# A decoder layer on eight cores: fillers and bias row of the first product, order of ScalarE's copies, and the pieces of the cross-attention loop dealt out anew

## The diff under test

The two bias fillers, two fillers behind the query-key product and three behind the transposes go; eleven instead of five stand ahead of the product, and its bias row is added last instead of first. On ScalarE the high parts of the weights go ahead of the qT copy and the two copies of the self values. On VectorE the low part of the first half chunk goes ahead of the router's steps. The first pieces' products are issued in another order around the self scores and the masks. In the loop the pieces stand between a cycle's scores and its weighing, `LATE` and `ORDER` deal them out differently, and two steps of VectorE move to other cycles. The bank that the router's product and the self values use changes too.

```diff
--- before.py
+++ after.py
@@ -52,20 +52,20 @@
 WP = 4
 HC = CH // 2
 BEFORE = 18
-LATE = (1, 1, 2, 2, 1, 1, 2, 2, 1, 1, 2, 2)
+LATE = (2, 1, 2, 1, 2, 1, 1, 1, 2, 2, 2, 1)
 
 
 DOWN_MAGNITUDES = (0, 1, 1, 2)
 FIRST_LATE = 3
-LOWS = {4: 2, 5: 6}
+LOWS = {4: 2, 5: 4}
 SUMS_AT = 3
-TERNARY_AT = (4, 5, 5, 6, 6, 9, 9, 10)
+TERNARY_AT = (5, 5, 6, 6, 7, 9, 9, 10)
 FINISH_AT = (7, 8)
 LATE_ROWS_AT = 3
 GAIN_AT = 8
 
 
-WARM_FIRST, WARM_BIAS, WARM_ROPE, WARM_TURN, WARM_OUT, WARM_NORM = 5, 2, 2, 3, 3, 23
+WARM_FIRST, WARM_OUT, WARM_NORM = 11, 3, 23
 SCALE = float(HD) ** -0.5
 CLIP = 50.0
 EXP_MAX = float(np.exp(np.float64(CLIP)))
@@ -189,7 +189,7 @@
 
             oT = rcos[:, 0:D].rearrange("p (k n) -> p k n", k=KD)
             x1T = qkr[:, 0:D].rearrange("p (k n) -> p k n", k=KD)
-            er = W[1][0:SLOT, 0:SLOT]
+            er = A[0][0:SLOT, 0:SLOT]
             sg = [early(f"sg{i}", [SLOT, SEQ + 4]) for i in range(3)]
             m8 = early("m8", [SLOT, 8])
             negm = early("negm", [SLOT, SEQ], BF16)
@@ -361,7 +361,9 @@
 
 
         VALUES = range(2, PIECES)
-        ORDER = [(n, r) for n in range(CHUNKS) for r in ((*VALUES, 0, 1) if n < 2 else (0, 1, *VALUES))]
+        ORDER = [(n, r) for n in range(3) for r in ((*VALUES, 0, 1) if n < 2 else (0, 1, *VALUES))]
+        ORDER += [(3, 0), (3, 2), (3, 1), (3, 3), (3, 4), (4, 0), (3, 5), (4, 2), (4, 1), (5, 0), (5, 1),
+                  *((4, r) for r in VALUES[1:]), *((5, r) for r in VALUES)]
         RINGS = [i % RING if i < BEFORE else i % 2 for i in range(len(ORDER))]
 
         def between(c):
@@ -454,21 +456,19 @@
         def _(te):
             def queries_keys():
 
+                te.wait_ge(first_in, 16)
+                for k in range(KD):
+                    te.matmul(S[2][:, 0:384], xTt[:, k, :], w1[:, k, :], start=k == 0, stop=False)
                 te.wait_ge(set_ones, 1)
                 te.wait_ge(brow_in, 16)
-                te.matmul(S[2][:, 0:384], ones[0:1, :], brow[0:1, 0:384], start=True, stop=False)
-                keep_warm(A[1], WARM_BIAS)
-                te.wait_ge(first_in, 16)
-                for k in range(KD):
-                    mm = te.matmul(S[2][:, 0:384], xTt[:, k, :], w1[:, k, :], start=False, stop=k == KD - 1)
-                mm.then_inc(qk_ready, 1)
+                te.matmul(S[2][:, 0:384], ones[0:1, :], brow[0:1, 0:384], start=False, stop=True).then_inc(qk_ready, 1)
 
             def route():
 
                 te.wait_ge(consts_in, 16)
                 for b in range(B):
                     for k in range(KD):
-                        mm = te.matmul(W[0][32 * b:32 * b + 32, 0:SLOT], w1r[:, k, :],
+                        mm = te.matmul(A[0][32 * b:32 * b + 32, 0:SLOT], w1r[:, k, :],
                                        xTt[:, k, SLOT * b:SLOT * b + SLOT], start=k == 0, stop=k == KD - 1)
                 mm.then_inc(route_ready, 1)
 
@@ -516,7 +516,7 @@
                 for b in range(B):
                     for k in range(KD + 1):
                         for j in range(2):
-                            o = A[0][SLOT * j:SLOT * j + SLOT, 128 * b:128 * b + 128]
+                            o = A[1][SLOT * j:SLOT * j + SLOT, 128 * b:128 * b + 128]
                             if k < KD:
                                 te.matmul(o, xTt[:, k, SLOT * b:SLOT * b + SLOT], wv1[:, k, :], start=k == 0, stop=False)
                             else:
@@ -700,21 +700,21 @@
                     te.matmul(bank[:, 0:512], warm_w[:, :], spread(warm_w[:, :], 1, 4), start=True, stop=True)
 
             te.wait_ge(set_warm, 1)
-            keep_warm(A[1], WARM_FIRST)
+            keep_warm(S[0], WARM_FIRST)
 
             queries_keys()
-            keep_warm(A[1], WARM_ROPE)
             route()
             self_values()
             turn_queries_keys()
-            keep_warm(A[1], WARM_TURN)
+            parts(0, 2, (0,))
             self_scores()
+            te.wait_ge(sig_steps, 2)
+            parts(2, 3, (0,))
+            parts(0, 3, (1,))
+            parts(0, 3, (2,))
             te.wait_ge(vbd_ready, 2)
-            te.wait_ge(sig_steps, 2)
-            parts(0, 4, (0,))
-            parts(0, 4, (1,))
+            parts(3, 4, range(3))
             masks()
-            parts(0, 4, (2,))
             parts(4, 6, range(3))
             parts(6, 8, (0,))
             turn_exponentials()
@@ -732,10 +732,10 @@
             pieces(15, BEFORE)
             for c in range(CYCLES):
                 scores(c)
+                pieces(*between(c))
                 if c > 0:
                     weigh(2 * c - 2)
                     weigh(2 * c - 1)
-                pieces(*between(c))
                 if c == SUMS_AT:
 
                     bank_free(3)
@@ -799,7 +799,7 @@
                 se.wait_ge(set_zero, 4)
                 se.wait_ge(v1_ready, 1)
                 se.copy(vbd[rows_j, :, :, HD * j:HD * j + HD].rearrange("p b g d -> p (b g) d"),
-                        A[0][rows_j, 0:D].rearrange("p (h d) -> p h d", d=HD)).then_inc(vbd_ready, 1)
+                        A[1][rows_j, 0:D].rearrange("p (h d) -> p h d", d=HD)).then_inc(vbd_ready, 1)
 
             def take_piece(i):
 
@@ -854,19 +854,18 @@
             se.activation(table[:, :], neg_half[:, :], ACT.Exp)
             se.wait_ge(set_cols, 1)
             se.wait_ge(route_ready, 1)
-            se.activation(er, W[0][0:SLOT, 0:SLOT], ACT.Exp, bias=nbr[0:SLOT, :], scale=-1.0).then_inc(er_ready, 1)
-            for j in range(2):
-                self_values(j)
+            se.activation(er, er, ACT.Exp, bias=nbr[0:SLOT, :], scale=-1.0).then_inc(er_ready, 1)
+            split_weights(0)
             se.wait_ge(qT_ready, 1)
             se.copy(qT[:, :, :].rearrange("p j n -> p (j n)"), S[0][:, 0:256]).then_inc(qT_copied, 1)
-            split_weights(0)
             se.wait_ge(half_in[1], 16)
             se.copy(chi[:, 0, 1, :, :], c0_raw[1]).then_inc(chi0_ready[1], 1)
             split_weights(1)
+            for j in range(2):
+                self_values(j)
             split_high(1)
-            take_pieces(0, 2)
+            take_pieces(0, 4)
             self_exponentials(0)
-            take_pieces(2, 4)
             self_exponentials(1)
             take_pieces(4, 6)
             for h, copied in enumerate((pTa_copied, pTb_copied)):
@@ -1059,12 +1058,12 @@
             ve.tensor_tensor(kbd[:, :, :, :],
                              spread(S[1][:, 0:128].rearrange("p (b k) -> p b k", b=B)[:, :, 0:SEQ], 2, 2),
                              spread(spread(d2, 1, B), 3, SEQ), ALU.mult).then_inc(kbd_ready, 1)
+            ve.wait_ge(chi0_ready[0], 1)
+            ve.tensor_tensor(clo[:, 0, 0, :, :], c0_raw[0], chi[:, 0, 0, :, :].bitcast(F32), ALU.subtract)\
+              .then_inc(clo0_ready[0], 1)
             ve.wait_ge(set_zero, 3)
             for part in range(1, 6):
                 route(part)
-            ve.wait_ge(chi0_ready[0], 1)
-            ve.tensor_tensor(clo[:, 0, 0, :, :], c0_raw[0], chi[:, 0, 0, :, :].bitcast(F32), ALU.subtract)\
-              .then_inc(clo0_ready[0], 1)
 
             for j in range(2):
                 ve.wait_ge(s1_ready, 1)
```

## What the kernel has to compute

```python
x = layernorm(x + self_attention(x))        # 56 tokens, 16 query heads, 8 KV heads, rope, top-28 keys by a router
x = layernorm(x + cross_attention(x, ctx))  # ctx: 1500 tokens a batch item, masked
x = layernorm(x + ffn(x))                   # rmsnorm, int8-like activations, ternary weights, silu

# self_attention
q, k, v = x @ Wq + bq, x @ Wk + bk, x @ Wv + bv ; q, k = rope(q), rope(k)
mask = top_k(sigmoid(x @ Wr + br))          # per head
out = softmax(where(mask, q k^T / 4, -inf)) @ v @ Wo + bo
# cross_attention
q, k, v = x @ Wq.T + bq, ctx @ Wk.T + bk, ctx @ Wv.T + bv
p = softmax(where(attend, clip(q k^T / 4, -50, 50), -50)) ; delta = rs * (p @ v @ Wo.T + bo)
out = layernorm(delta) * ln_gamma + ln_beta
```

## The kernel as it stood

| | |
|---|---|
| median of 3 runs | 102.8 us (102.79 to 102.85) |
| the profiled execution | 102.78 us |
| its span, slowest core (3) | 101.0 us |
| spans of the cores | 99.9 to 101.0 us |
| TensorE busy | 91.8 us (91%) |
| VectorE, ScalarE, GpSimd busy | 62.8, 56.9, 19.5 us |
| chain that ended last, by engine | PE 74%, issue 10%, ACT 6%, POOL 4%, DVE 3% |

### Profiler output for the unedited kernel

How to read it: one execution, slowest core, us unless ns; L and a number is a source line. 1 busy time by engine, 2 the same in 40 slices (tenths; PEclk the granted TensorE clock), 3 DMA queues, 4 the chain that set the end, 5 groups by cost and what they waited for, 6 DMA issues and landing times.

```text
span 101.0 us, 3683 instructions; the slowest of 8 cores (99.9 to 101.0 us)
## 1 busy us (share of the span) xinstructions
PE 91.8 (91%) x1615; PEld 70.7 (70%) x1615; DVE 62.8 (62%) x153; ACT 56.9 (56%) x99; POOL 19.5 (19%) x25
## 2 busy tenths in 40 slices
PE   5999999999999997999999999999699899987900
PEld 2253668899887985889997799988499774435800
DVE  5106384982452605478748899988787555877661
ACT  4000293888467969866966886886666920017300
POOL 7982049340028300000000000000000000260020
PEclk9999999999999999999999999999999999999996
DMA  3979999999970000000000000000000000000001
GB/s 80 289 192 292 298 324 315 340 289 335 248 245 16 0 0 0 6 10 0 6 0 6 0 6 6 0 6 0 6 6 0 0 6 0 0 0 6 0 0 45
DMA packets 2879, 8.54 MB, mean 85 GB/s; under 512 B 447, under 2 KB 1071, under 8 KB 2608
## 3 DMA queue, kind: packets, MB, share of 16 engines
q1 hardware_dynamic: 2792, 8.25, 27.1%
q10 hardware_dynamic: 72, 0.06, 0.2%
HBM read 8.20 MB, written 0.11 MB: 82 GB/s over the span
## 4 chain that ended last, share of the span: by engine, by line
PE 74%; issue 10%; ACT 6%; POOL 4%; DVE 3%; POOLq 1%; DVEq 0%; ACTq 0%
PE SC L617 13%; PE SC L653 13%; PE SC L622 12%; PE A L676 10%; PE A L700 4%; PE A L622 4%; ACT P L849 3%; PE A L617 3%; PE SC L463 3%; POOL small L968 2%; PE SC L459 2%; PE A L521 1%; POOL wv_lo L933 1%; PE A L694 1%; PE A L688 1%
## 5 line engine op out<-in xcount | busy, mean ns | idle before, releaser
L849 ACT ACTIVATE P<-SC,mbias,mscale 125x896 f32<-125x896 f32 (+1 forms) x25 | 25.3, 1066 | 8.2 <-PE SC L653 8.2
L1155 DVE TENSOR_SCALAR P<-P 125x896 f32<-125x896 f32 (+1 forms) x25 | 15.1, 608 | 11.9 <-ACT P L849 11.8
L653 PE MATMUL SC<-qbd,kst 32*125 32x112 f32 x384 | 13.7, 279 | 1.5 <-ACT kst L811 0.8
L653 PEld LDWEIGHTS SC<-qbd,kst 32*125 32x125 f32 x384 | 11.6, 183 | 4.5 <-ACT P L849 1.9
L968 POOL TENSOR_TENSOR small<-small,neg_half 128x1 f32<-128x1 f32 x4 | 2.2, 554 | 60.2 <-DVE small L1219 52.5
L676 PE MATMUL A<-P,v 125*32 125x56 f32 x768 | 12.2, 214 | 0.3 <-ACT v L814 0.3
L676 PEld LDWEIGHTS A<-P,v 125*32 125x32 f32 x768 | 10.4, 110 | 1.6 <-issue 0.4
L811 ACT ACTIVATE kst<-SC,consts_sb 128x500 f32<-128x500 f32 x10 | 6.7, 678 | 2.9 <-PE SC L617 2.9
L814 ACT COPY v<-SC 125x256 f32<-125x256 f32 x18 | 6.4, 371 | 3.1 <-PE SC L622 2.8
L622 PE MATMUL SC<-wv_hi,chi 128*125 128x256 f32 x36 | 7.5, 300 | 0.0
L979 DVE TENSOR_TENSOR clo<-craw,chi 128x1000 fp32r<-128x1000 f32 x5 | 6.0, 1193 | 2.4 <-ACT chi L825 2.4
(11 more groups left out here) (198 smaller groups left out, 151.1 us busy)
## 6 DMA issues: line engine op xcount, KB each, us to landing
craw<-in_ctx_in SPq DMA_DIRECT2D x5, 500.0 KB, 9.9
up_raw<-in_w_up SPq DMA_DIRECT2D x1, 1024.0 KB, 13.1
down_raw<-in_w_down SPq DMA_DIRECT2D x1, 1024.0 KB, 14.1
rl<-in_rows_late SPq DMA_DIRECT2D x1, 640.0 KB, 9.7
first_sb<-in_first SPq DMA_DIRECT2D x1, 512.0 KB, 3.9
wo<-in_w_o SPq DMA_DIRECT2D x2, 256.0 KB, 10.0
half<-in_values SPq DMA_DIRECT2D x1, 506.0 KB, 7.7
wk_raw<-in_w_k SPq DMA_DIRECT2D x1, 256.0 KB, 8.7
```

Source lines behind the costliest of these rows:

```text
L653: mm = te.matmul(S[rg][0:CT, n:n + PAIR], kst[b][rows_g, r, CT * (i + h):CT * (i + h) + CT], qbd[rows_g, b, r, :, :], start=h == r == 0, s ...
L849: se.activation(o[:, g, :], S4[0:CT, g, n:n + HQ], ACT.Exp, bias=mbias[:, t:t + 1], scale=mscale[:, t:t + 1]).then_inc(p2_exp, 1)
L1155: ve.tensor_scalar(part, part, EXP_MAX, EXP_MIN, ALU.min, ALU.max).then_inc(p2_clip, 1)
```

## Timing with the edit

Change in run time: -3.3%.

The changed kernel takes 99.5 us (99.43 to 99.52) against 102.82 us: ratio 0.9672, 95% interval 0.9653 to 0.9691, or 3.3 us less.

The account below looks back on a forecast made before the run. The prediction took TensorE's own queue to set the order up to the first cross scores, slow at the start. It summed 102.8 - 2.3 (start) - 1.4 (loop) = 99.1 us, range 98.2 to 100.6.

Parts of the forecast that it names:

- The start, forecast 2.3 us: Up to the first cross scores: K pieces start at 15.6 instead of 18.11 us, minus 2.5 us, of which 2.3 counted.
- product and bias row done at 7.8 us instead of 8.5: Behind eleven fillers lasting until about 5.8 us: query-key product 1.3 us and bias row 0.65 us, at the fast rate.
- The limit that was forecast next: Start, GpSimd: the second low half, 1.83 us long, ends near 13.9 us and becomes the new limit.
- 15.6 was forecast: Start: piece 3 and the masks follow the second low half until 15.6 us, where the K pieces then start.
- The loop, forecast 1.4 us: In the loop: filled exponentials wait, earlier K pieces and one V piece less in the last cycle give 1.4 us in all.
- The first term, 0.8 us: Loop: K pieces of the last chunk, made two cycles earlier, remove the 0.8 us wait for kst.
- The second term, counted at about 0.6 us: Last cycle: one V piece (0.8 us) less makes the filled 0.7 us exponentials wait pay; the exponentials then set the end.
- the 0.3 us wait for v: Last cycle: having one V piece less was also to end this 0.3 us wait.
- The strongest way to the other side: TensorE still slow after eleven fillers, product and bias end at 9.7 us, new waits on clips and banks: 103.2 us; slower 0.04.

## Review

### Why the prediction was right, and where it missed

**The main cause.** The kernel went from 102.82 to 99.5 us, mostly because TensorE's queue up to the first cross scores has less in it, runs at the fast rate earlier, and still has almost no wait. The changed start alone, with the old loop, took 2.5 us off (ratio 0.9755); the changed loop alone took 1.0 us off (0.9901). In the medians of the cores, product and bias row are done 0.3 us earlier, the stretch from there to the transposes of q and k is 0.8 us shorter, and the one from the transposes to the first K pieces 1.2 us; 0.3 us of this is lost again before the first cross scores. ScalarE's new order is what allows the fillers to go: with everything changed except that ScalarE again copied the self values and qT ahead of making wv_hi, the high part of V's weights, the kernel took 102.7 us (ratio 0.998), so the gain was gone. Here are the transposes (L481) and what followed in that run, TensorE on its slowest core (start us, us, engine, line, op; in brackets the idle time before and what ended it):

```profile
10.98 0.27 PE L481 MATMUL SC<-consts_sb,qkr 128*128 128x128 f32 x1
12.70 0.71 PE L622 MATMUL SC<-wv_hi,chi 128*125 128x256 f32 x4 [1.44 <-ACT wv_hi L794]
...
14.76 1.05 PE L622 MATMUL SC<-wv_lo,chi 128*125 128x256 f32 x4
```

in the changed kernel:

```profile
10.35 0.27 PE L481 MATMUL SC<-consts_sb,qkr 128*128 128x128 f32 x1
10.88 0.71 PE L622 MATMUL SC<-wv_hi,chi 128*125 128x256 f32 x4 [0.26 <-POOL chi L939]
...
12.43 0.63 PE L622 MATMUL SC<-wv_lo,chi 128*125 128x256 f32 x4
```

and in the kernel before:

```profile
12.43 0.81 PE L700 MATMUL A<-warm_w 128*128 128x512 bf16 x3
13.42 0.64 PE L492 MATMUL SC<-kbd,qT 32*64 32x112 f32 x32 [0.18 <-ACT qT L861]
14.03 0.70 PE L622 MATMUL SC<-wv_hi,chi 128*125 128x256 f32 x4
```

The same four products take 1.05 us in the first and 0.63 us in the second: after the 1.44 us of standing still the granted clock was 0.50 from 14.0 to 16.8 us. The K pieces came 4.9 us behind the transposes in the changed kernel; with ScalarE's old order they came 6.35 us behind them on the three cores where the clock held, and 7.8 to 7.9 us on the five where it fell. In the old kernel wv_hi stood behind the same copies, but three fillers ran ahead of the self scores there, the wait was 0.18 us and the granted clock stayed at 1.00; the changed kernel has real work in that place and no hole. The prediction had priced this order by its durations alone and named no loss of clock. The Trainium skill's "TensorE: Matmul & The Clock Gate", section "What's actually happening", says that "the default state is throttled, and activity releases the throttle"; the traces agree in both directions, with 0.44 us for the first fillers and 0.22 us later, and with the clock of 0.50 behind the hole.

**The total.** Forecast 99.1 us with a range of 98.2 to 100.6; measured 99.5 us. Forecast 3.7 us less, measured 3.3.

**The start, forecast 2.3 us: right in size, not in its steps.** The first cross scores start 2.16 us earlier on the slowest core, 1.87 us in the median. Forecast was a product wholly at the fast rate behind eleven fillers, product and bias row done at 7.8 us instead of 8.5. The rate was there for the whole product on five cores; on three it rose only during it (1.67 to 1.86 us instead of 1.3), the bias row took 0.84 us instead of 0.65, and both ended at 7.9 us on the slowest core and at 8.1 to 8.6 us elsewhere. The second part of the gain was larger than the two fillers in it: in the old kernel the slow rate lasted beyond the product on most cores, so that the transposes began 2.6 to 3.6 us behind it, and now they begin 2.2 us behind the bias row on all eight. The limit that was forecast next, the second low half on GpSimd near 13.9 us, was one on the slowest core only: it ended there at 13.75 us, and TensorE waited 0.13 us. On the other seven it ended at 13.0 to 13.5 us, before TensorE came to it, and TensorE's own queue set the time. The K pieces came at 15.2 to 15.8 us where 15.6 was forecast, so on those seven cores the number was met by another path than the forecast one, which is luck. On the slowest core the transfer of V's weights and the first half chunk landed only at 10.1 us, and TensorE waited for it; there a still earlier product would have bought nothing.

**What the fillers do.** The forecast counted them as an earlier product on every core. With five fillers, the bias row and two more ahead of the product again, the kernel was 0.7 us slower (ratio 0.9745 against 0.9679), with intervals that overlap a little. Over all executions behind these ratios the median core was 0.5 us and the last core 0.7 us later; in the two profiled ones it was 0.1 and 0.7 us. The fillers taken out are worth as much or more: two behind the product and three behind the transposes put back cost 0.9 us.

**The loop, forecast 1.4 us: too much by 0.4 to 0.5.** The forecast summed 0.8 us for K pieces made earlier and most of the 0.8 us of the V piece moved from the last cycle to the first. The loop alone gave 1.0 us, and the two traces give 0.49 us up to the last scores and 0.39 us behind them on the slowest core. Two terms were mis-sized. The first term, 0.8 us, measured 0.49. The wait for kst (the K pieces copied by ScalarE) did go, and so did the 0.7 us wait behind the first scores, but the piece put there takes 0.7 us itself, so that the first cycle is as long as before (3.4 us). Of the 0.8 us, 0.1 us came back because the K piece of chunk 4 now stands in the cycle after its low part is made and takes 1.67 us in the chain instead of 1.57; its last weights waited for that low part:

```profile
46.79 0.30 PEld L617 LDWEIGHTS SC<-clo,wk_hi 128*128 128x128 f32 x2 [0.26 <-DVE clo L978]
46.80 0.71 PE L617 MATMUL SC<-clo,wk_hi 128*128 128x500 f32 x2
```

Another 0.2 us is the product over the weights' sums, which takes 0.32 us in the chain instead of 0.12.

The second term, counted at about 0.6 us, measured 0.39. The forecast said that the 0.3 us wait for v ahead of the last weighing would end with it; it is still there. The last V piece's copy stands behind the last exponentials in ScalarE's queue, as before. The last weighing waits for that copy, so in the chain it starts 3.87 us behind the last scores in both kernels; what is gained is only that a single tile instead of two is left to weigh from there (0.82 us against 1.21 us in the chain):

```profile
75.04 2.33 ACT L849 ACTIVATE P<-SC,mbias,mscale 125x896 f32<-125x896 f32 x3 [0.98 <-PE SC L653]
...
77.25 0.38 ACT L814 COPY v<-SC 125x256 f32<-125x256 f32 x1
...
77.77 0.82 PE L676 MATMUL A<-P,v 125*32 125x56 f32 x32 [0.32 <-ACT v L814]
```

**The strongest way to the other side** was a start that gains nothing because TensorE is still slow, plus new waits in the loop, for 103.2 us. TensorE was indeed slow for all eleven fillers on five cores, but the rate rose before the product was done, and the new wait in the loop cost 0.1 us.

**What stays open.** The changes to VectorE's order and to the order of the first pieces were not tried alone. ScalarE's old order was not tried with the three fillers behind the transposes put back, so that these fillers kept the old kernel's clock up is argued from its trace, not shown by a run. Why the clock fell on five cores and not on cores 2, 6 and 7 behind the same wait isn't shown; nor is the cause of the one execution of 465 us.

### What to carry to other kernels

Before fillers are taken out of TensorE's queue, look for the hole they cover: fill it with real work by moving up what that work waits for, here one 0.6 us copy on ScalarE, and the fillers can go. With the fillers out and that copy left where it was, the hole cost 1.5 us and, on most cores, the slow rate behind it 1.5 us more. A gain on the product of the first microseconds is to be read on all cores, since the moment of the rate's rise differs from core to core and the slowest core is the time. When a piece is moved out of the last cycle, check whose copy the last consumer waits for: moving work in TensorE's queue doesn't shorten a wait that hangs on ScalarE's.

### What the runs showed of the hardware that was not expected

- A standstill of 1.4 us was followed by the 1.2 GHz level in the midst of dense work, on five of eight cores of the profiled execution; in each of the ten executions, five to seven cores had a mean granted clock of 0.975 or less. On the slowest core the granted clock was 0.83 over the first 1.3 us of work, 0.50 over the next 2.8 and 0.95 over the 1.8 after them. The fall cost 1.5 us, as much as the standstill.
- The granted clock in the profile's rows reads 1.00 over the first 5.7 us while a filler of 512 columns takes 0.44 us; durations, not the row, tell the level at the start.
- In the one execution of 465.03 us the 32 x 125 scores' products took 533 ns each on core 0, 682 on cores 1 to 4 and 992 on cores 5 to 7 instead of 279, with the granted clock at 1.00 in the records; ScalarE's exponentials and VectorE's steps on them were as long as ever (1064 and 608 ns). No run explains it.
